# Eight small tables summed on TensorE, row sums of two steps moved forward, 14 unread products ahead of the first table

## The chip, the cores and the metric

One core of one Trainium2 chip. The metric is the device time of one execution in microseconds (us), the median over runs of the same kernel. PE is TensorE, DVE VectorE, ACT ScalarE, POOL GpSimd and SP SyncE.

## What is computed

A recommendation tower. 39 embedding tables (vocabularies of 1000 to 125000 rows, 64 wide) are looked up for a batch of 2048; each row found is summed over its 64 columns; all 741 products of two such sums, with 16 dense features, go through three layers:

```python
e = jnp.stack([tbl_0[ids[:, 0]], ..., tbl_38[ids[:, 38]]], axis=1)
s = jnp.sum(e, axis=-1)                       # (2048, 39)
z = s[:, _ROW] * s[:, _COL]                   # (2048, 741)
h = jnp.concatenate([z, dense_ctx], axis=1)
h = jnp.maximum(h @ W_top1 + b_top1, 0.0)     # 757 -> 512
h = jnp.maximum(h @ W_top2 + b_top2, 0.0)     # 512 -> 256
y = h @ W_top3                                # 256 -> 1
```

Only the sum of a row counts, so a table can be summed first and its sums looked up.

## The kernel before

The 29 small tables (1000 or 1250 rows) are packed into `NQ` = 9 groups q of up to four, 32 table rows to a partition: one "piece" of 128 x 2048 numbers (1 MB) per group. The ten larger tables are gathered row by row with indirect DMAs from POOL (`gather(g, slot)`, L472, two tiles of 128 batch rows per step g, ten gathers each), and five of them are for later steps streamed in and summed instead ("strips", L456, L564, L824).

**The lookup: 36 turns.** A turn n is a pair (q, h): group q and a quarter h of the batch (512 rows). `turns` runs h = 0 to 3 for q = 0 to 6 (turns 0 to 27), then (7, 0) and (8, 0) (turns 28 and 29, `FIRST_DONE` = 29), then the rest of groups 7 and 8. In a turn

- PE's `select_inputs` (L942, one product of 512 columns, 69 rows) makes for turn n + 2 what ACT's `one_hot` (L781) turns into a one-hot of the high digit;
- PE's `select` (L951, two products of 512 columns) picks from `table` the 32 sums of each sample's partition, in one of three banks (`SEL_RING`);
- DVE's `keep` (L593) leaves the one of 32 that the low digit names, in `kept` (six slots);
- two turns after a group's last, PE's `collect` (L960) adds the group's four `kept` up into lanes of `looked_ps`, four products of 32 columns in four column groups.

**The tables of sums.** A piece comes by SP's queue (`load_piece`, L405, six slots), in the order `STREAM`. Groups 0, 1, 2, 3, 5, 6 and 8 are summed by DVE (`sum_half`, L530, two halves of 16 rows each, at the turns in `ON_VECTOR`), groups 4 and 7 by ACT (`sum_rows`, L816, 32 rows one by one, spread over turns 5 to 13 and 15 to 25). DVE then splits the sums into a high and a low part (`split_sums`, L543 and L545) and spreads them over `table` (`place`, L553). It does so for group q one turn before the first turn of q, ahead of that turn's `keep`. `select` of a group's first turn waits for `table_made`.

**SP's queue.** Pieces and the low digits (`low_spread`, L423) alternate. Then w1 waits until the pieces in slots 3 and 4 are summed, w2 for slot 5, the first strips for slots 0, 1 and 2, the next for w1 and w2 to be split. Everything in SP's queue is in this order.

**Row sums of steps.** `row_sums(g, t)` (L599, DVE) sums the gathered rows of a step. Those of step 0 stand at turns 26 and 27 (`ROW_TURNS`), those of step g + 1 in `step(g)`. POOL's `gather(2)` waits for the sums of step 0, `gather(3)` for those of step 1.

**After the turns** DVE makes z of step 0 (L630), PE transposes it (L995), ACT and DVE split it into parts (L834, L638), and seven calls of `step` run the layers on PE (L1019) beside the strips and five late tables.

Of the kernel before, what the change touches and what calls it, by code (L numbers as in the profile page):

```python
# [31 lines left out]
P = 128  # L32
# [6 lines left out]
D = 64  # L39
# [14 lines left out]
QT = 4  # L54
# [8 lines left out]

ON_SCALAR = {4: (5, 9), 7: (15, 11)}
ON_VECTOR = {0: (1, 0), 1: (1, 1), 4: (2, 0), 5: (2, 1), 8: (3, 0), 9: (3, 1), 16: (5, 0), 17: (5, 1),
             20: (6, 0), 21: (6, 1), 24: (8, 0), 25: (8, 1)}
STREAM = (0, 1, 2, 4, 3, 7, 5, 6, 8)
ROW_TURNS = {26: (0, 0), 27: (0, 1)}
A_RING = 2
# [82 lines left out]
def build(nc, ids, ids_T, dense, tables, small_rows, stream_rows, coef, const, w1, w2, b2, w3, rows_of_2, out):  # L152
# [8 lines left out]
    with ExitStack() as ctx:  # L161
        def sb(name, shape, dt=f32):
            return ctx.enter_context(nc.sbuf_tensor(name, shape, dt))
# [22 lines left out]
        blocks = const_sb[:, 0:4 * NQ].rearrange("p (q j) -> p q j", j=4)  # L186
        fold = const_sb[:, 4 * NQ:4 * NQ + LANES]

        WINDOW, OWN = {}, {}  # L190
        for n, width in enumerate((3, 4, 1)):
            WINDOW[width] = 4 * NQ + LANES + n * 2 * (LANES + 2)
            OWN[width] = 4 * NQ + LANES + 3 * 2 * (LANES + 2) + n
        looked_T = sb("looked_T", [P, QB])
        piece = sb("piece", [P, PIECE_SLOTS, ROWS_PER_PIECE * D])
        sums = sb("sums", [P, NQ, SMALL_LOW])
        sum_parts = sb("sum_parts", [P, 2, 2, SMALL_LOW], f32r)
# [89 lines left out]
        coef_made = sem("coef_made")  # L287
        piece_summed, row_summed = sem("piece_summed"), sem("row_summed")
        strip_summed, strip_row_summed = sem("strip_summed"), sem("strip_row_summed")
# [22 lines left out]

        def summed_by_vector(n):

            return 2 * sum(q not in ON_SCALAR for q in STREAM[:n + 1])

        def summed_by_scalar(n):
            return SMALL_LOW * sum(q in ON_SCALAR for q in STREAM[:n + 1])

# [30 lines left out]

        def share(n, span, total):

            turn = n - span[0]
            if not 0 <= turn < span[1]:
                return range(0)
            return range(total * turn // span[1], total * (turn + 1) // span[1])

        def uses_of(g):
# [25 lines left out]
        def _(sp):  # L384
            def wait_summed(n):

                if STREAM[n] in ON_SCALAR:
                    sp.wait_ge(row_summed, summed_by_scalar(n))
                else:
                    sp.wait_ge(piece_summed, summed_by_vector(n))  # L390

# [100 lines left out]
        def _(dve):  # L492
# [42 lines left out]
            def split_sums(q):  # L535

                if q in ON_SCALAR:
                    dve.wait_ge(row_summed, summed_by_scalar(piece_of(q)))
                else:
                    dve.wait_ge(piece_summed, summed_by_vector(piece_of(q)))  # L540
                if q > 1:
                    dve.wait_ge(table_made, q - 1)
                nc.vector.tensor_copy(sum_parts[:, q % 2, 0, :], sums[:, q, :]).then_inc(sums_split, 1)  # L543
                dve.wait_ge(sums_split, 2 * q + 1)
                nc.vector.tensor_tensor(sum_parts[:, q % 2, 1, :], sums[:, q, :],  # L545
                                        sum_parts[:, q % 2, 0, :].bitcast(f32),
                                        ALU.subtract).then_inc(sums_split, 1)
# [128 lines left out]
            def step(g):  # L676
# [36 lines left out]
                kept_of(1, 2)  # L713
                row_sums(g + 1, 0)
                h1_low(g, 0)
                row_sums(g + 1, 1)
                kept_of(2, 3)
# [22 lines left out]
            second_digits()  # L740
            features_of(1)
            for half in range(2):
                sum_half(0, half)
            dve.wait_ge(const_in, 16)
            split_sums(0)
            place(0)
            second_digits_of_streamed()
            for n, (q, h) in enumerate(turns):
                ahead = q + 1
                if n in ON_VECTOR:  # L750
                    sum_half(*ON_VECTOR[n])
                if n <= FIRST_DONE and ahead < NQ and n == first_turn(ahead) - 1:
                    split_sums(ahead)
                    place(ahead)
                if n in ROW_TURNS:
                    row_sums(*ROW_TURNS[n])
                if n in W1_TURNS:
                    w1_low(n - W1_TURNS[0])
                keep(n, sel_banks[n % SEL_RING])
# [15 lines left out]
        def _(act):  # L775
# [33 lines left out]

            def sum_rows(q, rows_):  # L810

                slot = piece_of(q) % PIECE_SLOTS
                act.wait_ge(piece_in[slot], 16 * (piece_of(q) // PIECE_SLOTS + 1))
                for row in rows_:
                    there = piece[:, slot, row * D:(row + 1) * D]
                    nc.scalar.activation(there, there, ACT.Copy,  # L816
                                         accum_out=sums[:, q, row:row + 1]).then_inc(row_summed, 1)

# [93 lines left out]
            for n, (q, h) in enumerate(turns):  # L912
                one_hot(n, a_banks[n % A_RING])
                if 0 <= n - W1_HIGH_TURN < K1:
                    w1_high(n - W1_HIGH_TURN)
                if n == FIRST_DONE + 3:
                    copy_looked(0, LANES, FIRST_DONE + 1)
                for summed_group, span in ON_SCALAR.items():
                    rows_ = share(n, span, SMALL_LOW)
                    if rows_:  # L920
                        sum_rows(summed_group, rows_)
            place_looked(0, back_first, 0, NG, F, 1)
# [15 lines left out]
        def _(pe):  # L938
# [6 lines left out]
            def select(n, bank_):  # L945

                u, _ = units[n]
                count = unit_rows(u)
                for half in range(2):
                    part = table[:, u, half, 0:count] if u < NQ else stream_table[:, u - NQ, half, :]  # L950
                    last = nc.tensor.matmul(bank_[0:count, :], part, onehot[:, n % HOT_RING, :],  # L951
                                            start=(half == 0), stop=(half == 1))
                last.then_inc(sel_done, 1)

            def collect(n, group, first, last):
# [218 lines left out]
            for n in range(A_RING):  # L1174
                pe.wait_ge(featT_made, units[n][1] + 1)
                select_inputs(n, a_banks[n])
            for n, (q, h) in enumerate(turns):
                pe.wait_ge(onehot_made, n + 1)
# [12 lines left out]
                if n == first_turn(q):  # L1191
                    pe.wait_ge(table_made, q + 1)
                select(n, sel_banks[n % SEL_RING])
                if n == 2:
                    pe.wait_ge(const_in, 16)
# [57 lines left out]
def constants():  # L1253
# [7 lines left out]
    windows = np.zeros((P, 3, 2 * (LANES + 2)), np.float32)  # L1261
    own = np.zeros((P, 3), np.float32)
    for n, width in enumerate((3, 4, 1)):
        windows[row, n, ONE_AT + row % width] = 1
        own[:, n] = row // width
    return np.concatenate([blocks.reshape(P, -1), fold, windows.reshape(P, -1), own], axis=1)

# [44 lines left out]
```

## Time and profile before

| | us |
|---|---|
| median of 3 runs (235.46 to 243.28) | 235.81 |
| the profiled run | 236.71 |
| its span | 234.9 |
| PE busy in it | 188.9 (80%) |
| PEld busy (weight loads) | 148.3 (63%) |
| DVE busy | 143.2 (61%) |
| POOL busy | 126.3 (54%) |
| ACT busy | 112.5 (48%) |

The times of all rows are from the start of the span. A timeline row is: start, length, engine, line, operation, output<-input, shapes, count, and in brackets the idle time of the engine just before with what ended it.
### The profile page before, as it was taken

To read this page: it belongs to the slowest core of one execution; us is meant where nothing else is said; L and a number is where in the kernel's file an instruction comes from. 1 tells how busy PE (TensorE), PEld (TensorE's weight loads), DVE (VectorE), ACT (ScalarE), POOL (GpSimd) and SP (SyncE) were. 2 spreads that over 40 slices of the span, in tenths; PEclk is the share of its full clock that TensorE was granted. 3 is DMA by queue.
4 is the path that set the end of the run, shared out by engine and by line. 5 is a ranking of instruction groups with operands and counts; after the bars stand their busy time and mean duration, and the time that the engine had idled before them with its cause. 6 is when DMAs were issued, how large, how long until landed. Compare 5 with 4: busy or idle time off the path is not lost.

```text
span 234.9 us, 3442 instructions
## 1 busy us (share of the span) xinstructions
PE 188.9 (80%) x1160; PEld 148.3 (63%) x1160; DVE 143.2 (61%) x222; ACT 112.5 (48%) x512; POOL 126.3 (54%) x136
## 2 busy tenths in 40 slices
PE   0538489979959597989439688988889999999993
PEld 0415144335413267889339577778689889999882
DVE  2149866498985847888357649549825715425415
ACT  2083198597554245739453494377352331512420
POOL 3777777771057777677777746774750771000000
PEclk9999965796788979999967889999999999999999
DMA  5949999990493518569628891610110110000000
GB/s 137 295 158 315 338 341 392 350 303 14 138 345 140 162 22 277 179 175 338 250 40 307 321 388 26 209 24 15 26 28 0 20 28 11 3 0 0 3 0 1
DMA packets 12604, 35.93 MB, mean 153 GB/s; under 512 B 3245, under 2 KB 4639, under 8 KB 11436
## 3 DMA queue, kind: packets, MB, share of 16 engines
q1 hardware_dynamic: 8492, 31.52, 39.3%
q0 software_dynamic: 4096, 4.20, 7.8%
q8 instruction: 9, 0.15, 0.3%
q14 instruction: 7, 0.06, 0.1%
HBM read 35.63 MB, written 0.08 MB: 152 GB/s over the span
## 4 chain that ended last, share of the span: by engine, by line
PE 52%; DVE 17%; DMA 16%; ACT 8%; issue 5%; SPq 1%; DVEq 0%; ACTq 0%
PE h_ps L1019 20%; PE looked_ps L960 6%; DMA piece<-in_stream 6%; DVE strip_sums L564 5%; PE h_ps L951 5%; DMA piece<-in_small 4%; ACT piece L824 4%; DMA low_dram<-kept 4%; PE h_ps L1052 4%; PE zt_ps L995 3%; PE sel_ps L951 3%; PE a_ps L942 2%; DVE kept L593 2%; DMA kept<-in_ids_T 2%; DVE z L630 2%
## 5 line engine op out<-in xcount | busy, mean ns | idle before, releaser
L472 POOL DMA_INDIRECT rows<-in_tbl,ids_sb x128 | 125.5, 980 | 67.7 <-issue 37.2
L1019 PE MATMUL h_ps<-zt_hi,w_hi 128*128 128x256 f32 x168 | 48.1, 286 | 1.3 <-DVE zt_lo L638 1.3
L1019 PE MATMUL h_ps<-zt_hi,w_lo 128*128 128x256 f32 x168 | 47.6, 283 | 0.0
L1019 PE MATMUL h_ps<-zt_lo,w_hi 128*128 128x256 f32 x168 | 47.6, 283 | 0.0
L1019 PEld LDWEIGHTS h_ps<-zt_hi,w_hi 128*128 128x128 f32 x168 | 32.3, 192 | 2.9 <-issue 2.4
L1019 PEld LDWEIGHTS h_ps<-zt_lo,w_hi 128*128 128x128 f32 x168 | 32.3, 192 | 0.5
L1019 PEld LDWEIGHTS h_ps<-zt_hi,w_lo 128*128 128x128 f32 x168 | 32.2, 192 | 0.0
L824 ACT ACTIVATE piece<-piece 128x64 f32<-128x64 f32 x120 | 28.8, 248 | 6.9 <-DMA piece<-in_stream 6.9
L564 DVE TENSOR_REDUCE strip_sums<-piece 128x25 f32<-128x1600 f32 (+1 forms) x15 | 26.6, 1788 | 0.0
L653 DVE SCALAR_TENSOR_TENSOR h_lo<-h_ps,h_hi 128x512 fp32r<-128x512 f32 x14 | 9.6, 688 | 25.2 <-ACT h_hi L846 25.2
L942 PE MATMUL a_ps<-featT,coef_sb 69*128 69x512 f32 x26 | 14.5, 557 | 12.8 <-ACT onehot L781 10.1
L951 PE MATMUL h_ps<-onehot,table 128*96 128x512 f32 (+1 forms) x48 | 19.7, 499 | 5.1 <-DVE table L553 5.1
L824 ACT ACTIVATION_READ_ACCUMULATOR piece<-piece 128x1 f32 x120 | 23.2, 193 | 0.0
L593 DVE SCALAR_TENSOR_TENSOR kept<-low_spread,const_sb,h_ps 96x512 f32<-96x512 uint8 (+1 forms) x24 | 17.6, 738 | 7.6 <-PE h_ps L951 7.6
L942 PEld LDWEIGHTS a_ps<-featT,coef_sb 69*128 69x128 f32 x26 | 6.0, 233 | 25.2 <-ACT onehot L781 15.1
L1019 PE MATMUL h_ps<-h_hi,w_hi 128*128 128x256 f32 x52 | 17.1, 328 | 5.3 <-DVE h_lo L653 5.3
L530 DVE TENSOR_REDUCE sums<-piece 128x16 f32<-128x1024 f32 x14 | 16.8, 1208 | 7.3 <-DMA piece<-in_small 7.3
L834 ACT ACTIVATE zt_hi<-zt_ps 128x512 fp32r<-128x512 f32 x20 | 11.3, 595 | 20.6 <-PE zt_ps L995 20.6
L846 ACT ACTIVATE h_hi<-h_ps 128x512 fp32r<-128x512 f32 x14 | 8.3, 594 | 26.6 <-PE h_ps L1019 26.6
L781 ACT ACTIVATE onehot<-a_ps 128x512 fp32r<-128x512 f32 x26 | 15.3, 589 | 11.2 <-PE a_ps L942 11.1
L995 PE MATMUL zt_ps<-ident,z 128*128 128x128 f32 x80 | 12.7, 301 | 8.9 <-DVE z L630 3.3
L638 DVE TENSOR_TENSOR zt_lo<-zt_ps,zt_hi 128x512 fp32r<-128x512 f32 x20 | 13.2, 686 | 8.0 <-ACT zt_hi L834 8.0
(120 smaller groups left out, 349.9 us busy)
## 6 DMA issues: line engine op xcount, KB each, us to landing
piece<-in_small SPq DMA_DIRECT2D x9, 1024.0 KB, 14.2
piece<-in_stream SPq DMA_DIRECT2D x10, 800.0 KB, 6.3
piece<-in_stream SPq DMA_DIRECT2D x10, 768.0 KB, 6.9
rows<-in_tbl,ids_sb POOLq DMA_INDIRECT x128, 2.4
piece<-in_w SPq DMA_DIRECT2D x2, 768.0 KB, 9.2
low_spread<-low_dram SPq DMA_DIRECT2D x6, 192.0 KB, 8.9
low_spread<-low_dram SPq DMA_DIRECT2D x3, 256.0 KB, 17.5
piece<-in_w SPq DMA_DIRECT2D x1, 512.0 KB, 4.0
```

The lines of the kernel that those rows point to most:

```text
L472: nc.gpsimd.indirect_dma_start(out=rows[:, slot, t, f * D:(f + 1) * D], out_offset=None, in_=tables[f], in_offset=bass.IndirectOffsetOnAxi ...
L530: nc.vector.tensor_reduce(sums[:, q, now], piece[:, n % PIECE_SLOTS, :].rearrange("p (r d) -> p r d", d=D)[:, now, :], axis=AX.X, op=ALU.a ...
L564: nc.vector.tensor_reduce(strip_sums[:, i, first:last], piece[:, slot, 0:(last - first) * D].rearrange("p (r d) -> p r d", d=D), axis=AX.X ...
L593: nc.vector.scalar_tensor_tensor(out=kept[0:count, n % KEPT_RING, :], in0=spread, scalar=const_sb[0:count, own:own + 1], in1=bank_[0:count ...
L638: nc.vector.tensor_tensor(zt_lo[:, part], zt_banks[banks, c][:, :], zt_hi[:, part].bitcast(f32), ALU.subtract).then_inc(zt_lo_made, 1)
L781: nc.scalar.activation(onehot[:, n % HOT_RING, :], bank_[:, :], ACT.Relu).then_inc(onehot_made, 1)
L824: nc.scalar.activation(there, there, ACT.Copy, accum_out=strip_sums[:, i, first + row:first + row + 1]).then_inc(strip_row_summed, 1)
L942: nc.tensor.matmul(bank_[:, :], coef_sb[0:KF, u, :], featT[0:KF, h * QB:(h + 1) * QB], start=True, stop=True).then_inc(a_done, 1)
L951: last = nc.tensor.matmul(bank_[0:count, :], part, onehot[:, n % HOT_RING, :], start=(half == 0), stop=(half == 1))
L960: nc.tensor.matmul(looked_ps[group * LANES:(group + 1) * LANES, :], const_sb[0:count, start:start + LANES], kept[0:count, n % KEPT_RING, : ...
L995: last = nc.tensor.transpose(zt_banks[banks, c][:, (k * TT + t) * P:(k * TT + t + 1) * P], z[:, parity, t, (2 * c + k) * P:(2 * c + k + 1) ...
L1019: last = nc.tensor.matmul(out_ap, lhs[a][:, k, m * P:(m + 1) * P], rhs[b][:, k * NB:(k + 1) * NB], start=(k == 0 and (a, b) == terms[0]), ...
```

## The change

- Groups 1 to 8 (`ON_TENSOR`) are summed on PE. The host lays their pieces out anew: a partition holds one of two row parities and one of 64 columns d, and the free dimension runs over the row pairs and the 128 table partitions. `sum_on_tensor(q)` multiplies `pair_ones` (128 x 32, ones for the two halves of the partitions) with the piece in four products of 512 columns into four column groups of `zt_ps[0]`. ACT copies the bank to `sums_T` (`copy_sums`, two turns after by its own count), PE turns it with four transposes of 128 x 128 into `zt_ps[1]` (`turn_sums`, a turn after the sum), and DVE's `split_sums` reads it from there.
- The sum of group q stands at turn `tensor_turn(q)`: four turns ahead of the first turn of q (0, 4, 8, 12, 16, 20 for q = 1 to 6), 24 for q = 7, 25 for q = 8. `turn_sums(q)` waits for the copy and for the split of the group before.
- `sum_half` remains for group 0 only, `sum_rows` goes. `STREAM` is 0 to 8 in order; SP waits for a piece's sum on PE.
- `row_sums` of step 0 move from turns 26 and 27 to 10 and 11, those of step 1 from `step(0)` to turns 29 and 34.
- `second_digits_of_streamed` moves ahead of the sums of group 0.
- PE makes 14 products of the size of `select_inputs` (`WARM`), into a bank that nobody reads, behind the first two `select_inputs` and ahead of turn 0.

```diff
-ON_SCALAR = {4: (5, 9), 7: (15, 11)}
-ON_VECTOR = {0: (1, 0), 1: (1, 1), 4: (2, 0), 5: (2, 1), 8: (3, 0), 9: (3, 1), 16: (5, 0), 17: (5, 1),
-             20: (6, 0), 21: (6, 1), 24: (8, 0), 25: (8, 1)}
-STREAM = (0, 1, 2, 4, 3, 7, 5, 6, 8)
-ROW_TURNS = {26: (0, 0), 27: (0, 1)}
+ON_TENSOR = tuple(range(1, 9))
+STREAM = tuple(range(9))
+ROW_TURNS = {10: (0, 0), 11: (0, 1), 29: (1, 0), 34: (1, 1)}
+WARM = 14
...
+        def sums_of(q):
+            if q in ON_TENSOR:
+                return zt_ps[1][:, :].rearrange("p (b g r) -> p b g r", b=QT, g=QT)[:, :, :, 0:2]
+            return sums[:, q, :].rearrange("p (b g r) -> p b g r", b=QT, g=QT)
...
+        def tensor_turn(q):
+            return min(first_turn(q), FIRST_DONE - 1) - 4 + (q == NQ - 1)
...
             def split_sums(q):
-                if q in ON_SCALAR:
-                    dve.wait_ge(row_summed, summed_by_scalar(piece_of(q)))
+                if q in ON_TENSOR:
+                    dve.wait_ge(sums_turned, ON_TENSOR.index(q) + 1)
...
-                row_sums(g + 1, 0)
+                if (g + 1, 0) not in ROW_TURNS.values():
+                    row_sums(g + 1, 0)
...
+            second_digits_of_streamed()
             for half in range(2):
                 sum_half(0, half)
             dve.wait_ge(const_in, 16)
             split_sums(0)
             place(0)
-            second_digits_of_streamed()
             for n, (q, h) in enumerate(turns):
                 ahead = q + 1
-                if n in ON_VECTOR:
-                    sum_half(*ON_VECTOR[n])
...
+            def copy_sums(q):
+                count = ON_TENSOR.index(q) + 1
+                if count > 1:
+                    act.wait_ge(sums_turned, count - 1)
+                else:
+                    act.wait_ge(high_digits_made, 2)
+                act.wait_ge(tensor_summed, count)
+                nc.scalar.activation(sums_T[:, :], zt_ps[0][:, :], ACT.Copy).then_inc(sums_copied, 1)
...
+                for of in ON_TENSOR:
+                    if n == tensor_turn(of) + 2:
+                        copy_sums(of)
...
+            def sum_on_tensor(q):
+                n = piece_of(q)
+                pe.wait_ge(piece_in[n % PIECE_SLOTS], 16 * (n // PIECE_SLOTS + 1))
+                if ON_TENSOR.index(q) > 0:
+                    pe.wait_ge(sums_copied, ON_TENSOR.index(q))
+                for group in range(QT):
+                    last = nc.tensor.matmul(zt_ps[0][group * LANES:(group + 1) * LANES, :], pair_ones,
+                                            piece[:, n % PIECE_SLOTS, group * QB:(group + 1) * QB],
+                                            start=True, stop=True)
+                last.then_inc(tensor_summed, 1)
+
+            def turn_sums(q):
+                count = ON_TENSOR.index(q) + 1
+                pe.wait_ge(sums_copied, count)
+                if count > 1:
+                    pe.wait_ge(sums_split, 2 * ON_TENSOR[count - 2] + 2)
+                for b in range(QT):
+                    last = nc.tensor.transpose(zt_ps[1][:, b * P:(b + 1) * P], sums_T[:, b * P:(b + 1) * P],
+                                               ident[:, :])
+                last.then_inc(sums_turned, 1)
...
+            pe.wait_ge(featT_made, QUADS)
+            for _ in range(WARM):
+                nc.tensor.matmul(zt_ps[1][:, :], featT[0:KF, 0:P], featT[0:KF, 0:QB], start=True, stop=True)
             for n, (q, h) in enumerate(turns):
...
                 select(n, sel_banks[n % SEL_RING])
+                for of in ON_TENSOR:
+                    if n == tensor_turn(of):
...
+                        sum_on_tensor(of)
+                    if n == tensor_turn(of) + 1:
+                        turn_sums(of)
...
+        if q in ON_TENSOR:
+            by_digit = small[q].reshape(P, QT, QT, 2, D)
+            small[q] = by_digit.transpose(3, 4, 2, 1, 0).reshape(P, -1)
```

## Rows read from the trace of the kernel before

**Rows 1.** The page, section 2: granted TensorE clock in 40 slices of 5.87 us

```profile
PEclk9999965796788979999967889999999999999999
```

**Rows 2.** Busy us by stretch: stretch, length, PE, PEld, DVE, ACT, POOL, clock, DMA share, GB/s

```profile
29.90:44.80 14.90, 14.40 (x41) 6.31 (x41) 9.28 (x16) 11.88 (x71) 11.24 (x13) 0.54 1.03 373
44.80:56.00 11.20, 8.93 (x44) 4.20 (x40) 9.98 (x17) 9.92 (x56) 7.13 (x8) 0.94 0.72 220
```

**Rows 3.** The timeline of ACT from 14 to 76 us: feature copy, row sum, copy of looked_ps

```profile
14.56 0.60 ACT L807 ACTIVATE featT<-h_ps 69x512 fp32r<-69x512 f32 x1
...
28.52 0.26 ACT L816 ACTIVATE piece<-piece 128x64 f32<-128x64 f32 x1 [5.17 <-DMA piece<-in_small]
...
75.02 0.59 ACT L786 ACTIVATE looked_T<-looked_ps 32x512 f32<-32x512 f32 x1 [2.40 <-PE looked_ps L960]
```

**Rows 4.** The timeline of PE from 18 to 148 us

```profile
18.57 1.17 PE L951 MATMUL sel_ps<-onehot,table 128*96 128x512 f32 x2 [2.09 <-DVE table L553]
19.54 0.63 PE L942 MATMUL h_ps<-featT,coef_sb 69*128 69x512 f32 x1
...
20.82 0.63 PE L942 MATMUL a_ps<-featT,coef_sb 69*128 69x512 f32 x1
...
24.39 0.68 PE L951 MATMUL h_ps<-onehot,table 128*96 128x512 f32 x2 [0.39 <-DVE table L553]
...
29.88 0.50 PE L942 MATMUL a_ps<-featT,coef_sb 69*128 69x512 f32 x1 [3.13 <-ACT onehot L781]
...
35.53 1.94 PE L960 MATMUL looked_ps<-kept,const_sb 96*32 96x512 f32 x8
...
45.12 0.62 PE L951 MATMUL h_ps<-onehot,table 128*96 128x512 f32 x2
...
45.82 0.63 PE L951 MATMUL sel_ps<-onehot,table 128*96 128x512 f32 x2
...
47.48 0.67 PE L951 MATMUL h_ps<-onehot,table 128*96 128x512 f32 x2 [0.79 <-DVE table L553]
...
48.22 0.62 PE L951 MATMUL h_ps<-onehot,table 128*96 128x512 f32 x2
48.77 1.06 PE L960 MATMUL looked_ps<-kept,const_sb 96*32 96x512 f32 x8
...
50.10 0.62 PE L951 MATMUL sel_ps<-onehot,table 128*96 128x512 f32 x2
...
53.14 0.71 PE L951 MATMUL h_ps<-onehot,table 128*128 128x512 f32 x2 [1.48 <-DVE table L553]
...
65.95 0.69 PE L951 MATMUL h_ps<-onehot,table 128*128 128x512 f32 x2 [1.24 <-DVE table L553]
...
68.04 0.83 PE L951 MATMUL h_ps<-onehot,table 128*96 128x512 f32 x2 [1.16 <-DVE table L553]
...
82.61 1.94 PE L995 MATMUL zt_ps<-ident,z 128*128 128x128 f32 x8 [2.90 <-issue]
...
147.09 0.66 PE L995 MATMUL zt_ps<-ident,z 128*128 128x128 f32 x4 [0.42 <-DVE zt_lo L638]
```

**Rows 5.** The timeline of DVE from 45 to 80 us

```profile
45.88 0.74 DVE L593 SCALAR_TENSOR_TENSOR kept<-low_spread,const_sb,h_ps 96x512 f32<-96x512 uint8 x1 [1.79 <-PE h_ps L951]
46.55 0.17 DVE L543 CAST sum_parts<-sums 128x32 fp32r<-128x32 f32 x1
...
46.98 0.36 DVE L553 TENSOR_TENSOR table<-sum_parts,const_sb 128x192 fp32r<-128x192 f32 x1
...
63.56 0.81 DVE L599 TENSOR_REDUCE s<-rows 128x10 f32<-128x640 f32 x1
...
79.85 0.74 DVE L593 SCALAR_TENSOR_TENSOR kept<-low_spread,const_sb,h_ps 96x512 f32<-96x512 uint8 x1 [0.68 <-PE h_ps L951]
```

**Rows 6.** The chain that ended last, in order of time: start, us, what

```profile
108.95 7.35 DMA piece<-in_stream
```

**Rows 7.** The page, section 5: count, busy us, mean ns, idle before, releaser

```profile
L530 DVE TENSOR_REDUCE sums<-piece 128x16 f32<-128x1024 f32 x14 | 16.8, 1208 | 7.3 <-DMA piece<-in_small 7.3
```

More of the change, by code:

```diff
@@ L187, in build @@
         fold = const_sb[:, 4 * NQ:4 * NQ + LANES]
+        PAIR_ONES = 4 * NQ + LANES + 3 * 2 * (LANES + 2) + 3
+        pair_ones = const_sb[:, PAIR_ONES:PAIR_ONES + LANES]
         WINDOW, OWN = {}, {}
@@ L194, in build @@
         looked_T = sb("looked_T", [P, QB])
+        sums_T = looked_T
         piece = sb("piece", [P, PIECE_SLOTS, ROWS_PER_PIECE * D])
-        sums = sb("sums", [P, NQ, SMALL_LOW])
+        sums = sb("sums", [P, 1, SMALL_LOW])
         sum_parts = sb("sum_parts", [P, 2, 2, SMALL_LOW], f32r)
@@ L287, in build @@
         coef_made = sem("coef_made")
-        piece_summed, row_summed = sem("piece_summed"), sem("row_summed")
+        piece_summed, tensor_summed = sem("piece_summed"), sem("tensor_summed")
+        sums_copied, sums_turned = sem("sums_copied"), sem("sums_turned")
         strip_summed, strip_row_summed = sem("strip_summed"), sem("strip_row_summed")
@@ L311, in piece_of, with split_of @@
             return STREAM.index(q)
[L313 to L318, printed above, removed]
+        def sums_of(q):
+            if q in ON_TENSOR:
+                return zt_ps[1][:, :].rearrange("p (b g r) -> p b g r", b=QT, g=QT)[:, :, :, 0:2]
+            return sums[:, q, :].rearrange("p (b g r) -> p b g r", b=QT, g=QT)
+        def split_of(q, part):
+            return sum_parts[:, q % 2, part, :].rearrange("p (b g r) -> p b g r", b=QT, g=QT)
+        def tensor_turn(q):
+            return min(first_turn(q), FIRST_DONE - 1) - 4 + (q == NQ - 1)
         LAST = NQ - 2
@@ L349, in first_turn @@
             return [of for of, _ in turns].index(q)
[L351 to L356, printed above, removed]
         def uses_of(g):
@@ L385, in wait_summed @@
             def wait_summed(n):
-                if STREAM[n] in ON_SCALAR:
-                    sp.wait_ge(row_summed, summed_by_scalar(n))
+                if STREAM[n] in ON_TENSOR:
+                    sp.wait_ge(tensor_summed, ON_TENSOR.index(STREAM[n]) + 1)
                 else:
-                    sp.wait_ge(piece_summed, summed_by_vector(n))
+                    sp.wait_ge(piece_summed, 2)
             def wait_strip(strip):
@@ L535, in split_sums @@
             def split_sums(q):
-                if q in ON_SCALAR:
-                    dve.wait_ge(row_summed, summed_by_scalar(piece_of(q)))
+                if q in ON_TENSOR:
+                    dve.wait_ge(sums_turned, ON_TENSOR.index(q) + 1)
                 else:
-                    dve.wait_ge(piece_summed, summed_by_vector(piece_of(q)))
+                    dve.wait_ge(piece_summed, 2)
                 if q > 1:
                     dve.wait_ge(table_made, q - 1)
-                nc.vector.tensor_copy(sum_parts[:, q % 2, 0, :], sums[:, q, :]).then_inc(sums_split, 1)
+                nc.vector.tensor_copy(split_of(q, 0), sums_of(q)).then_inc(sums_split, 1)
                 dve.wait_ge(sums_split, 2 * q + 1)
-                nc.vector.tensor_tensor(sum_parts[:, q % 2, 1, :], sums[:, q, :],
-                                        sum_parts[:, q % 2, 0, :].bitcast(f32),
+                nc.vector.tensor_tensor(split_of(q, 1), sums_of(q), split_of(q, 0).bitcast(f32),
                                         ALU.subtract).then_inc(sums_split, 1)
@@ L713, in step @@
                 kept_of(1, 2)
-                row_sums(g + 1, 0)
+                if (g + 1, 0) not in ROW_TURNS.values():
+                    row_sums(g + 1, 0)
                 h1_low(g, 0)
-                row_sums(g + 1, 1)
+                if (g + 1, 1) not in ROW_TURNS.values():
+                    row_sums(g + 1, 1)
                 kept_of(2, 3)
@@ L808, in feature_copy @@
                                      ACT.Copy).then_inc(featT_made, 1)
[L810 to L817, printed above, removed]
+            def copy_sums(q):
[6 more added lines that the diff above has]
+                nc.scalar.activation(sums_T[:, :], zt_ps[0][:, :], ACT.Copy).then_inc(sums_copied, 1)
             def sum_strip_rows(i, rows_):
@@ L917, in _ @@
                     copy_looked(0, LANES, FIRST_DONE + 1)
[L918 to L921, printed above, removed]
+                for of in ON_TENSOR:
+                    if n == tensor_turn(of) + 2:
+                        copy_sums(of)
             place_looked(0, back_first, 0, NG, F, 1)
@@ L1193, in _ @@
                 select(n, sel_banks[n % SEL_RING])
+                for of in ON_TENSOR:
+                    if n == tensor_turn(of):
+                        if of == ON_TENSOR[0]:
+                            pe.wait_ge(featT_made, 2)
+                            pe.wait_ge(const_in, 16)
+                        sum_on_tensor(of)
+                    if n == tensor_turn(of) + 1:
+                        turn_sums(of)
                 if n == 2:
@@ L1262, in constants @@
     own = np.zeros((P, 3), np.float32)
+    pairs = np.repeat(np.eye(2, LANES, dtype=np.float32), D, axis=0)
     for n, width in enumerate((3, 4, 1)):
@@ L1265, in constants @@
         own[:, n] = row // width
-    return np.concatenate([blocks.reshape(P, -1), fold, windows.reshape(P, -1), own], axis=1)
+    return np.concatenate([blocks.reshape(P, -1), fold, windows.reshape(P, -1), own,
+                           pairs], axis=1)
 def kernel(**inputs):
```

## The prediction

> **What bounds the kernel now.** I read the 40 slices of the page first, for the granted clock of TensorE. After the first 90 us it is full but for a dip near 120 to 130; before that it falls and rises several times [rows 1]. Then I took the busy times by stretch. From 29.9 to 44.8 us PE is busy 14.40 of 14.90 us at a granted clock of 0.54, so at the lower of its two levels (1.2 GHz) nearly all the time. From 44.8 to 56.0 the clock is 0.94 (2.4 GHz nearly throughout) and the busiest engine is DVE, 9.98 of 11.20 us [rows 2]. So the stage in question, the 36 turns of the lookup, has three bounds one after another: late pieces, then a slow TensorE, then DVE. The timelines of the engines show each. ACT stands 5.17 us before its first row sum, because the fourth piece lands at 28.5 us [rows 3]. ACT makes the one-hots too, so PE stands 3.13 us before 29.88, and from there on it runs slow. In the fast stretch every fourth turn begins when DVE has placed the next table: PE waits 0.79 us before 47.48 [rows 4].
>
> The stage ends on DVE: the last `kept` (turn 35) starts at 79.85 [rows 5]. All that follows hangs on it: z, its transposes, the seven steps. The largest stall of the steps, the strip that ACT awaits until 116.3 (issued when DVE has summed another strip at 108.95 [rows 6]), starts from inside the steps and moves with them. So I work out when `kept` of turn 35 starts and leave the 155.05 us from there to 234.9 as they are.
>
> **Prices, in the order of the stage.**
>
> *The 14 unread products.* They start when the fourth feature copy is done, 14.56 + 0.60 = 15.2 us [rows 3]. They are of the size of `select_inputs` (69 rows, 512 columns). Three 512-column products take 19.54 to 20.82, 0.427 us each, the lower clock (1.2 GHz); a turn at the higher one takes 45.12 to 45.82, 0.70 for three, 0.23 each [rows 4]. So they cost 14 x 0.427 = 6.0 us, or 3.2 at full speed: PE is free at 21.2, or at 18.4. Before, PE worked without a break from 18.57 and its pace rose at about 24.3 [rows 4], 5.7 us later; the 14 products last about as long, so I take 21.2 and the full clock behind them. After the input product of turn 2, `select(0)` starts at 21.5 instead of 18.57: 2.9 late. What they buy is the pace from there: the turn before cost 1.28 here.
>
> *DVE loses its row sums of tables.* 12 of 14 reduces of 1.2 us go, 14.5 us [rows 7], and ACT loses its 64 rows with the wait of 5.17. Both leave the path: DVE then has four `kept` of 0.66 and one split and placing of 0.8 in a table, 3.5 us, and PE has more. The digits of the streamed tables move into the idle time in which DVE awaits the first piece (7.3 in [rows 7]); that cover holds, cost nothing.
>
> *PE gains per table* four products of 32 columns over the piece, in four column groups as in `collect`. The trace has no such sum, but it has the four `collect` of a table. Turn 17 to turn 18 with them between takes 48.22 to 50.10 = 1.88, 1.18 more than 0.70 [rows 4]. So 1.18 at full clock; slow, four `collect` take 1.94 against 1.06 [rows 4]. I take 1.18 (bounds 0.9 to 2.0). Then four transposes of 128x128: 0.66 with their drain at full clock, 0.97 for four of the eight that take 1.94 slow [rows 4]. I put 0.50, and 0.15 of waiting: the ACT copy of 128x512 takes 0.59, hand-overs besides [rows 3], and PE has one turn of 0.70 to cover it. Together 0.65 (bounds 0.4 to 1.2).
>
> The Trainium skill (TensorE: Matmul & The Clock Gate, Part 4: PE-mode transpose) gives about 275 ns for one such transpose in a kernel, as an estimate 1.1 us for four; this trace has them at 0.66 with the drain, and by the page's figure the sum would be 8 x 0.6 = 5 us higher.
>
> *A table's pitch at full clock.* Turn 16 to turn 18, with one `collect` group, takes 47.48 to 50.10 = 2.62. Turn 18 to turn 20 is, without DVE's sums, what 14 to 16 was: 45.12 to 47.48 = 2.36, set by `kept` (starts 0.76 after the select, 0.67 long), the split (0.43) and the placing on DVE [rows 4, 5]. The split now reads PSUM; no row prices that for 32 elements, I add 0.10 (bounds 0 to 0.3). Pitch: 2.62 + 1.18 + 0.65 - 0.10 (one refill less, as transposes and `collect` stand together) + 2.46 = 6.8 us. DVE's order keeps the split behind `kept` of the turn before, so the 0.8 us in which PE stands there stays. Before, the pitch from turn 16 to turn 20 was 5.7 (47.48 to 53.14), and the mean from turn 4 at 24.39 to turn 28 at 65.95, slow clock and late piece in it, 41.56/6 = 6.9 [rows 4]. So the change swaps a bound on DVE and a slow clock for a bound on a fast PE and wins 0.1 a table.
>
> *The row sums of steps 0 and 1* (two of each, 0.8 us) [rows 5] stand on DVE at turns 10, 11, 29 and 34, where it has 1 us and more free per turn of inserted products; nothing. Their gathers are done: of the 40 of both steps 13 + 8 are issued after 29.9 us [rows 2], so the 20 of step 0 are out by 31, and turn 11 comes after 38. In step 0 their absence saves nothing, as DVE there waits for PE's first layer. If that cover failed, 0.8 us each.
>
> *The walk.* Turn 4: 21.5 + 2.62 + 0.65 (no `collect` yet, a sum in its place) + 2.46 = 27.2. Piece 4 landed at 28.5 and is wanted by turn 8, at 34; no piece is late any more. Turn 24: 27.2 + 5 x 6.8 = 61.2. Here two tables stand close: the sum of table 8 is inserted at turn 25, so turn 26 is at 61.2 + 4.35 + 1.18 = 66.7. Its transposes wait for the split of table 7 (`sums_split`), which DVE makes behind `kept` of turn 26: 0.76 + 0.67 + 0.43 + 0.10 = 1.96, then 0.50 and 0.33 for the next input product: turn 27 at 69.5. Queued behind that wait on PE are the selects of turns 27 and 28, and behind those all of DVE. Turn 29 awaits `kept` 27, split and placing of table 8, 2.4: 71.9, against 68.04 [rows 4]. From there to `kept` of turn 35 took 11.8 us (68.04 to 79.85) [rows 4, 5], of which about 1.5 was the slow clock (0.9 in four `collect`, 0.6 in a turn). I take 10.3 (bounds 10.3 and 11.8): 82.2. That is 2.3 us later.
>
> **Forecast.** 234.9 + 2.3 = 237.2 us of span. The profiled run took 236.71 for its 234.9, 0.9 over the median of 235.81; on the median it is 235.8 + 2.3 = 238.1. Its own range is 234 to 241: the bounds of sum, transposes and PSUM read (about -0.6 to +1 a table over 6 tables) and 0 to 2.9 for the opening products.
>
> **Rivals.**
>
> *The clock falls again.* Before, it fell after PE's idle times of 3.13, 1.48 and 1.24 us [rows 4]. The change leaves 0.8 a table, 1.5 at turn 26 and about 1 at turn 28. Against it: from 44.8 to 51 it held with such gaps. If it falls, a table costs 4 x 1.28 + 1.94 + 1.94 + 0.97 + 0.3 = 10.3 instead of 6.8: one slow table 241.6, two 245.1. It makes the kernel slower by over 2% from 1.4 slow tables on.
>
> *PE hides the inserted products (the other side).* If sum and transposes are taken up by the waits that are there, a pitch is PE's bare work: 4 x 0.70 + 1.0 + 1.0 + 0.44 = 5.3, with refills 5.6. That is 1.2 x 6 = 7.2 less: 230.9. It decides from a pitch of 5.6 on. For it: PE stands up to 1.5 us before tables in the fast stretch. Against it: the order of DVE's split, which I read in the code.
>
> *The opening products run fast.* If the clock rises inside them, `select(0)` is at 18.7 to 20: 236.
>
> *The transposes cost 0.24 each,* as in the slow row, at full clock too: 4 us more, 242.
>
> **Chances.** Forecast with up to one slow table, and the fast opening: 0.46. Two or more slow tables 0.24, dear transposes or a dearer PSUM read 0.05: slower 0.29. Hidden products, or more of them hidden than I see: 0.25. A measurement can tell about 2%, 4.7 us: faster is below 231.1, slower above 240.5. The range takes in the hidden products and two slow tables: 229.5 to 245.5.
>
> **What would show it.** `select(0)` at 21 to 21.6; a pitch of `table` placings of 6.6 to 7 with a granted clock over 0.9 from 22 to 60 us; PE busiest in that stretch, DVE under 65%; a wait of PE for `sum_parts` of about 1.5 us near turn 26; `kept` 35 near 82; steps of the old length. Wrong if the placings come 5.6 apart (hidden), if three products take 1.28 us at 40 us (clock), or if the steps change their length by more than 1 us.

## The result

The changed kernel takes 241.28 us in the median (240.08 to 242.34, four runs), the kernel before 236.52 (235.46 to 243.28, the three runs shown and one more). The ratio is 1.0215 with a 95% interval of 1.0136 to 1.0294: slower, by 1.4 to 2.9%; whether by more than the 2% that the prediction set as its line stays open. 238.1 had been forecast, with a range of 229.5 to 245.5. The profiled run took 240.08 us, its span is 238.3; that of before was 234.9, so the two traces differ by 3.4 us.

The kernel before spreads widely, from 229 to 244 us over all its runs, and its granted clock over the span spreads with it (one run at 0.963 took 230.59 us, one at 0.906 took 238.31). A ratio with an interval compares only each kernel's runs within 1.5% of its fastest, which for the kernel before are its luckiest, and the medians are over all runs.

The page of the changed kernel, its clock in 40 slices of 5.96 us, against [rows 1]:

```profile
PEclk9999999999999997999976979999999999999999
```

And two stretches of the lookup, columns as in [rows 2]:

```profile
29.90:44.80 14.90, 13.26 (x74) 5.32 (x73) 9.22 (x18) 5.75 (x10) 11.24 (x13) 1.00 1.02 376
44.80:56.00 11.20, 10.29 (x58) 4.70 (x54) 5.45 (x12) 5.20 (x10) 8.46 (x10) 1.00 0.87 268
```

The slow stretch is gone: 1.00 where [rows 2] has 0.54. DVE's busy time from 44.8 to 56 has fallen from 9.98 to 5.45 us, and PE is now the busiest. Yet the stage is not shorter. The timeline of PE in the changed kernel, the opening first:

```profile
15.57 6.34 PE L1204 MATMUL zt_ps<-featT 69*128 69x512 f32 x14 [1.54 <-ACT featT L809]
...
22.13 1.05 PE L953 MATMUL sel_ps<-onehot,table 128*96 128x512 f32 x2
23.12 1.94 PE L964 MATMUL zt_ps<-piece,const_sb 128*32 128x512 f32 x8
...
26.43 0.90 PE L975 MATMUL zt_ps<-ident,looked_T 128*128 128x128 f32 x4
...
29.74 0.68 PE L953 MATMUL h_ps<-onehot,table 128*96 128x512 f32 x2 [0.78 <-DVE table L555]
```

`select` of turn 0 starts at 22.13 instead of 18.57 [rows 4], and the products behind it still go at the slow pace, 1.94 for the first sum; the pace rises near 26.5. Turn 4 starts at 29.74, against 24.39. Then one whole table, turns 12 to 16, and the places near turn 26:

```profile
43.23 0.68 PE L953 MATMUL sel_ps<-onehot,table 128*96 128x512 f32 x2 [0.82 <-DVE table L555]
43.83 1.06 PE L964 MATMUL zt_ps<-piece,const_sb 128*32 128x512 f32 x8
44.83 0.50 PE L944 MATMUL h_ps<-featT,coef_sb 69*128 69x512 f32 x1
45.16 0.63 PE L953 MATMUL h_ps<-onehot,table 128*96 128x512 f32 x2
45.68 0.66 PE L975 MATMUL zt_ps<-ident,looked_T 128*128 128x128 f32 x4
46.26 1.07 PE L984 MATMUL looked_ps<-kept,const_sb 96*32 96x512 f32 x8
...
47.60 0.63 PE L953 MATMUL h_ps<-onehot,table 128*96 128x512 f32 x2
...
49.98 0.68 PE L953 MATMUL h_ps<-onehot,table 128*96 128x512 f32 x2 [0.83 <-DVE table L555]
...
63.93 0.70 PE L953 MATMUL sel_ps<-onehot,table 128*128 128x512 f32 x2 [0.89 <-DVE table L555]
...
69.19 0.62 PE L953 MATMUL h_ps<-onehot,table 128*128 128x512 f32 x2
71.16 0.63 PE L975 MATMUL zt_ps<-ident,looked_T 128*128 128x128 f32 x4 [1.35 <-DVE sum_parts L548]
...
74.23 0.68 PE L953 MATMUL h_ps<-onehot,table 128*96 128x512 f32 x2 [0.82 <-DVE table L555]
```

A table takes 49.98 - 43.23 = 6.75 us: the sum 1.0, the transposes 0.58, `collect` 1.0, four turns, and 0.83 of standing before the table that DVE places. At turn 26 PE stands 1.35 us for the split of the table before. The end of the stage on DVE:

```profile
69.94 0.75 DVE L595 SCALAR_TENSOR_TENSOR kept<-low_spread,const_sb,h_ps 128x512 f32<-128x512 uint8 x1 [2.54 <-PE h_ps L953]
...
83.08 0.81 DVE L601 TENSOR_REDUCE s<-rows 128x10 f32<-128x640 f32 x1
83.81 1.43 DVE L595 SCALAR_TENSOR_TENSOR kept<-low_spread,const_sb,h_ps 96x512 f32<-96x512 uint8 x2
```

The last two `kept` stand in one row, so that of turn 35 starts at 83.81 + 0.67 = 84.5, 4.6 us after [rows 5]. From there to the end it is 153.8 us, 1.2 less than before. In the chain of the changed kernel (start, us, what) the strip that ACT awaits took 6.46 us where [rows 6] has 7.35:

```profile
113.04 6.46 DMA piece<-in_stream
```

### The profile page after: what moved, and what is told of

Its sections match the earlier page's. It is cut to its first block, busy times and chain, and to the rows that moved or that the text cites. A ratio compares the mean times of both kernels' runs of the same rounds, so it can differ in the third digit from the quotient of the medians.

```text
span 238.3 us, 3553 instructions
## 1 busy us (share of the span) xinstructions
PE 196.6 (82%) x1270; PEld 151.3 (64%) x1270; DVE 130.9 (55%) x210; ACT 102.7 (43%) x392; POOL 125.0 (52%) x136
## 4 chain that ended last, share of the span: by engine, by line
PE 58%; DVE 16%; DMA 10%; ACT 8%; issue 6%; SPq 0%; DVEq 0%; ACTq 0%
PE h_ps L1043 19%; PE looked_ps L984 6%; DMA piece<-in_stream 6%; DVE strip_sums L566 5%; DMA rows<-in_coef 4%; PE h_ps L953 4%; PE zt_ps L964 4%; ACT piece L827 4%; PE h_ps L1076 4%; PE sel_ps L953 3%; PE zt_ps L1019 3%; PE zt_ps L1204 3%; DVE z L632 2%; PE a_ps L944 2%; PE zt_ps L975 2%
## 5 line engine op out<-in xcount | busy, mean ns | idle before, releaser
L475 POOL DMA_INDIRECT rows<-in_tbl,ids_sb x128 | 124.2, 970 | 72.8 <-issue 37.2
L1019 PE MATMUL zt_ps<-ident,z 128*128 128x128 f32 x80 | 11.8, 286 | 9.1 <-DVE z L632 3.3
L953 PE MATMUL h_ps<-onehot,table 128*96 128x512 f32 (+1 forms) x48 | 15.8, 411 | 4.1 <-DVE table L555 4.1
L944 PE MATMUL a_ps<-featT,coef_sb 69*128 69x512 f32 x26 | 12.3, 475 | 8.1 <-ACT onehot L783 5.5
L1019 PEld LDWEIGHTS zt_ps<-ident,z 128*128 128x128 f32 x80 | 9.0, 144 | 11.2 <-DVE z L632 4.1
L595 DVE SCALAR_TENSOR_TENSOR kept<-low_spread,const_sb,sel_ps 96x512 f32<-96x512 uint8 (+1 forms) x12 | 8.9, 743 | 12.3 <-PE sel_ps L953 12.3
## 6 DMA issues: line engine op xcount, KB each, us to landing
piece<-in_w SPq DMA_DIRECT2D x2, 768.0 KB, 10.3
```

What stands on the lines that cost most here:

```text
L475: nc.gpsimd.indirect_dma_start(out=rows[:, slot, t, f * D:(f + 1) * D], out_offset=None, in_=tables[f], in_offset=bass.IndirectOffsetOnAxi ...
L595: nc.vector.scalar_tensor_tensor(out=kept[0:count, n % KEPT_RING, :], in0=spread, scalar=const_sb[0:count, own:own + 1], in1=bank_[0:count ...
L944: nc.tensor.matmul(bank_[:, :], coef_sb[0:KF, u, :], featT[0:KF, h * QB:(h + 1) * QB], start=True, stop=True).then_inc(a_done, 1)
L1019: last = nc.tensor.transpose(zt_banks[banks, c][:, (k * TT + t) * P:(k * TT + t + 1) * P], z[:, parity, t, (2 * c + k) * P:(2 * c + k + 1) ...
```

## The experiments

The measure of the stage is the start of `kept` of turn 35 in the profiled run, called its end below: 79.9 before, 84.5 changed. The medians of the kernel before beside the runs are 236.52, 236.83 and 236.16 us in the three rounds of measuring.

**Without the unread products.**

```diff
-WARM = 14
+WARM = 0
```

> The changed kernel without its 14 unread products. In the changed kernel they take 6.3 us (15.57 to 21.9), select of turn 0 starts at 22.13 instead of 18.57, and the pace is slow until 26.6. My theory: they buy nothing; without them select of turn 0 starts at 18.6 to 19, the pace rises some 6 us later as in the kernel before, turn 4 starts near 26.5 instead of 29.74, and the median falls by about 3 us, to 238. Rival: they are what brings the clock up and keeps it; without them the pace stays slow for one or two tables (3.5 us each), and the median is 241 to 248.

Measured: 237.44, 238.35 and 239.11 us, and one of 982.78 that says nothing of the kernel (median of the four 238.73, of the three 238.35). End of the stage at 80.7, 3.8 earlier. PE's timeline:

```profile
18.82 1.17 PE L953 MATMUL sel_ps<-onehot,table 128*96 128x512 f32 x2 [1.99 <-DVE table L555]
19.91 1.94 PE L964 MATMUL zt_ps<-piece,const_sb 128*32 128x512 f32 x8
...
22.38 0.63 PE L953 MATMUL h_ps<-onehot,table 128*96 128x512 f32 x2
...
25.86 0.67 PE L953 MATMUL h_ps<-onehot,table 128*96 128x512 f32 x2 [0.79 <-DVE table L555]
```

The pace is fast from 22.4 on, 3.6 us after `select(0)`, and turn 4 starts at 25.86 instead of 29.74. The granted clock over the span is 0.971 in this profile, as with the products. So they put `select(0)` back by 3.3 us and the end by 3.8, and the clock is no better for them; the rival fell.

**Twice as many unread products.**

```diff
-WARM = 14
+WARM = 28
```

> The changed kernel with 28 unread products of 69 rows instead of 14. If such products never raise the clock, all 28 take 0.43 us each, select of turn 0 starts 6 us later (28.1), the pace rises 3 to 5 us after that, and the kernel takes 246 to 247. If the clock only needs more time, it rises within them, near 25 to 27, and select of turn 0 starts at 25 to 26.5: 241 to 243.

Measured: 247.42 (246.65 and 248.19), end at 90.2.

```profile
16.13 12.31 PE L1204 MATMUL zt_ps<-featT 69*128 69x512 f32 x28 [1.54 <-ACT featT L809]
...
28.67 1.05 PE L953 MATMUL sel_ps<-onehot,table 128*96 128x512 f32 x2
29.65 1.94 PE L964 MATMUL zt_ps<-piece,const_sb 128*32 128x512 f32 x8
...
31.97 0.63 PE L953 MATMUL h_ps<-onehot,table 128*96 128x512 f32 x2
32.44 0.60 PE L975 MATMUL zt_ps<-ident,looked_T 128*128 128x128 f32 x4
```

12 us of products without a gap leave the clock at its lower level; it rises some 3 us after `select(0)` once more. So it is not time under load alone that brings it up here.

**Unread products of 128 rows.**

```diff
+            pe.wait_ge(onehot_made, 1)
...
-                nc.tensor.matmul(zt_ps[1][:, :], featT[0:KF, 0:P], featT[0:KF, 0:QB], start=True, stop=True)
+                nc.tensor.matmul(zt_ps[1][:, :], onehot[:, 0, 0:P], onehot[:, 0, :], start=True, stop=True)
```

> The changed kernel with 14 unread products that span all 128 rows of the array (the first one-hot against itself) in place of 69 rows of features. In all four profiles with the 14 products of 69 rows these ran at the slow pace to their end, and the pace rose only 2.5 to 4.5 us after select of turn 0 began, as it rises 3.4 to 5.7 us after it without them. Theory: it is the 69 rows that leave the clock where it is; with 128 rows the pace rises within the 14 products or at once behind them, turn 4 starts near 27 instead of 29.7 and the median falls by 2 us. Rival: products that follow no other work, whatever their rows, do not raise it, or the one-hot is too sparse: rise near 26 again, 241.

Measured: 240.74 (239.01 to 241.5; ratio to the kernel before 1.017, 1.0061 to 1.0279). End at 83.8.

```profile
17.14 6.31 PE L1205 MATMUL zt_ps<-onehot 128*128 128x512 f32 x14 [2.11 <-ACT onehot L783]
23.25 0.43 PE L944 MATMUL a_ps<-featT,coef_sb 69*128 69x512 f32 x1
23.52 0.63 PE L953 MATMUL sel_ps<-onehot,table 128*96 128x512 f32 x2
24.08 1.07 PE L964 MATMUL zt_ps<-piece,const_sb 128*32 128x512 f32 x8
...
29.00 0.67 PE L953 MATMUL h_ps<-onehot,table 128*96 128x512 f32 x2 [0.80 <-DVE table L555]
```

Here the pace is fast right behind the 14 products, with the first sum at 1.07. They started 1.6 us later (they wait for a one-hot, and the features came 1.0 later) and turn 4 is still 0.7 earlier; from `select(0)` to turn 4 it is 5.5 us, against 7.6 in the changed kernel and 6.4 and 6.9 in two more profiles with its opening. So the 128 rows did what the 69 did not, in this one profile; but the rise comes at their end, turn 4 is at 29.0 and not near 27, and what is gained behind them does not pay for their 6 us. The median's fall of 0.5 us is within the noise: as a gain the theory missed, as a reading of the clock it held.

**The kernel before with the 14 products.** The same loop with its wait, inserted after the first two `select_inputs`.

> The kernel before with the 14 unread products in the same place. Theory: select of turn 0 starts 3 us later and the slow stretch after 30 us comes all the same, since it follows from PE's wait for the fourth piece: 0 to 3 us slower, 236.5 to 239.5. Rival: the pace comes up earlier and holds, the slow stretch goes: 4 to 6 us faster, 231.

Measured: 236.4 (232.69 to 237.8), the runs of before beside it 236.83. No change that can be told in the median; the ratio of the best runs is 1.0266 (1.0142 to 1.0391). The profiled run, at 232.69 the fastest of four, had only a short slow stretch there, and its stage ended at 75.7:

```profile
29.90:44.80 14.90, 12.63 (x55) 5.76 (x47) 12.53 (x22) 14.57 (x86) 11.24 (x13) 0.89 1.02 361
```

The clock is 0.89 where [rows 2] has 0.54. The turns start later, so PE waits there 0.77 us for a one-hot and not 3.13, though the fourth piece came no sooner (29.8). The other three runs had clocks of 0.935 to 0.942 over the span against 0.963 of this one. How long the slow stretches of the kernel before are differs from run to run.

**Split and placing two turns ahead.**

```diff
-                if n <= FIRST_DONE and ahead < NQ and n == first_turn(ahead) - 1:
-                    split_sums(ahead)
-                    place(ahead)
+                for ahead in range(1, NQ):
+                    if n == first_turn(ahead) - 2:
+                        split_sums(ahead)
+                        place(ahead)
```

> The changed kernel with the split and placing of a table on DVE two turns ahead of its first turn instead of one. My theory: PE's wait of 0.8 us for each table (seven times) and the 1.35 us at the second transposes of turn 26 go, 5.6 + 1.35 = 7 us, to 234, and the pitch of tables falls from 6.75 to 5.9. Rival: something else of DVE or ACT is late next (kept, one-hots), the pitch stays over 6.4 and the median falls by under 2.5 us.

Measured: 235.28 (231.91 to 238.9; two of the four runs had clocks of 0.928 and 0.935, the other two 0.97), end at 76.9, 7.6 earlier. One table of PE, with no wait before it:

```profile
35.78 0.63 PE L954 MATMUL h_ps<-onehot,table 128*96 128x512 f32 x2
36.34 1.06 PE L965 MATMUL zt_ps<-piece,const_sb 128*32 128x512 f32 x8
...
41.51 0.63 PE L954 MATMUL sel_ps<-onehot,table 128*96 128x512 f32 x2
```

The pitch is 5.73 us. That is PE's bare work, and the 0.8 at each table and the 1.35 at turn 26 were what the walk said they were.

**The same edit on the kernel before.**

> The kernel before with only the split and placing of tables two turns ahead. Theory: DVE bounds there in the fast stretch and PE in the slow one, so the waits of PE before tables shrink by less than in the changed kernel: 1 to 4 us faster, 233 to 235.5. Rival: as in the changed kernel, 6 to 7 us: 230.

Measured: 236.14 (232.92 to 237.1), beside 236.83: 0.7 us less, not told from none. That is above the theory's range of 233 to 235.5 and far from the rival. The profiled run had slow stretches (0.927 over the span), and its stage ended at 77.8, 2.1 earlier.

**One column group of four.**

```diff
-                for group in range(QT):
+                for group in range(QT if q == ON_TENSOR[0] else 1):
                     last = nc.tensor.matmul(zt_ps[0][group * LANES:(group + 1) * LANES, :], pair_ones,
```

> The changed kernel with only one of the four products of a sum on TensorE from the second of these tables on (three quarters of the sums of seven tables are left out). Theory: the four column groups run side by side, so a sum's 1.0 us does not shrink and the median stays within 1 us of the changed kernel. Rival: the four add up, each 0.25 us, and seven tables save 0.75 each, 5 us, to 236.

Measured: 241.58 (240.42 to 244.5). The same, and so is the row:

```profile
36.36 1.04 PE L964 MATMUL zt_ps<-piece,const_sb 128*32 128x512 f32 x2
37.34 0.50 PE L944 MATMUL h_ps<-featT,coef_sb 69*128 69x512 f32 x1
```

The next product starts 0.98 us after it, against 1.00 with four. The column groups do run side by side.

**Row sums back in their old places.**

```diff
-ROW_TURNS = {10: (0, 0), 11: (0, 1), 29: (1, 0), 34: (1, 1)}
+ROW_TURNS = {26: (0, 0), 27: (0, 1)}
```

> The changed kernel with the row sums of steps 0 and 1 where they were (turns 26 and 27, and inside the first step). Theory: DVE stands 1 to 2.5 us ahead of kept in those turns, so it costs nothing either way: within 1 us of the changed kernel. Rival: the gathers of steps 2 and 3, which wait for these sums, come 20 us later and collide with the strips: 1 to 3 us slower; or, the other way, the early gathers are what delays pieces and strips: 1 to 3 us faster.

Measured: 242.48 (240.26 to 243.08), 1.2 over the changed kernel's median; the profiled spans are 238.5 and 238.3. Nothing that can be told apart. The end is at 83.5, 1.0 earlier, because the pace rose earlier in this profile; from turn 4 to the end it is 54.8 us, as in the changed kernel (54.7).

**Only two groups on TensorE, the rest of the change kept.** Groups 4 and 7 only; `sum_half` of the other six at the old turns of `ON_VECTOR`; row sums of step 0 at turns 13 and 14; `sums` and the waits on it are fitted to that.

```diff
-ON_TENSOR = tuple(range(1, 9))
+ON_TENSOR = (4, 7)
+ON_VECTOR = {0: (1, 0), 1: (1, 1), 4: (2, 0), 5: (2, 1), 8: (3, 0), 9: (3, 1), 16: (5, 0), 17: (5, 1),
+             20: (6, 0), 21: (6, 1), 24: (8, 0), 25: (8, 1)}
...
-ROW_TURNS = {10: (0, 0), 11: (0, 1), 29: (1, 0), 34: (1, 1)}
+ROW_TURNS = {13: (0, 0), 14: (0, 1), 29: (1, 0), 34: (1, 1)}
```

> The changed kernel with only groups 4 and 7 summed on TensorE and the other six on DVE at their old turns; the 14 unread products and the late split stay. Theory: the sums and transposes of six tables are what the change gives away: DVE bounds them at 5.7 us against 6.75 on PE, so 5 to 6 us less than the changed kernel, 235 to 236. Rival: the pitch is not the point and the opening products alone explain the loss: 240 to 241.

Measured: 238.69 (234.45 to 239.16), between the two expectations. End at 78.4, 6.1 earlier, as the theory has it. But in that profile 5.2 of the 6.1 us are lost behind the stage, which takes 159.0 us from its end (the changed kernel 153.8), 2.1 of them in the awaited strip (8.51 against 6.46). And the clock over the span is 0.928 to 0.935 in three of four runs and 0.963 in the one of 234.45, where the changed kernel had 0.957 to 0.972. The slow stretches are back, in the stage and behind it, and the median keeps 2.6 us. That less work on PE brings them back was not shown: the last kernel below has the same two groups on TensorE and runs at 0.955 to 0.977.

**Both edits together.** Early split and `WARM = 0`.

> The changed kernel with the earlier split of tables and without the unread products. Alone they moved kept of turn 35 from 84.5 to 76.9 and to 80.6. Theory: the two add up, kept of turn 35 starts at 73, and the median falls by about 10 us from 241.3 to 231 to 232, 2% below the kernel before. Rival: the pace of TensorE without the unread products is a matter of luck, and with denser turns or less dense ones it stays slow somewhere: 235 to 239.

Measured over 12 runs: 231.56 (229.68 to 233.06), against 236.83 for the kernel before beside it (17 runs, 230.59 to 244.08), 2.2% less by the medians; against the best runs of the kernel before the ratio is 0.9997 (0.9926 to 1.0069), so against those nothing is gained. End at 71.8. The stage gained 12.6 us on the changed kernel and the span only 8.0. PE's longest wait in step 1 shows where part of it went (first row this kernel, second the changed one). It ends behind the strip, whose transfer took 9.33 us here:

```profile
116.03 0.58 PE L1044 MATMUL h_ps<-h_hi,w_hi 128*128 128x256 f32 x1 [7.26 <-DVE h_lo L655]
123.76 0.58 PE L1043 MATMUL h_ps<-h_hi,w_hi 128*128 128x256 f32 x1 [4.35 <-DVE h_lo L655]
102.45 9.33 DMA piece<-in_stream
```

What makes the transfer longer was not tried.

**Early split, no unread products, two groups on TensorE.** Groups, `sum_half` and row sums as in the run with only two groups on TensorE, with the early split and `WARM = 0` of the last.

> As the kernel with the earlier split and no unread products, but only groups 4 and 7 (those of ScalarE before) are summed on TensorE, the other six on DVE again at their old turns; row sums of step 0 at turns 13 and 14. Theory: PE loses 1.8 us in six of eight tables, DVE bounds at 5.7 us a table, and what the change won (no wait of ScalarE for the fourth piece) stays: kept of turn 35 at 70 to 73, 228 to 231. Rival: with less work PE's pace falls to the slow one as in the kernel before from 30 to 45 us, kept of turn 35 at 76 to 80: 234 to 238.

Measured over six runs: 227.75 (226.28 to 229.74), 3.8% under the 236.83 of before and 5.6% under the changed kernel; the ratio to the best runs of before is 0.9848 (0.977 to 0.9925), faster even against those. End at 70.3. It is the fastest version found: its slowest run is faster than the fastest of before beside it. Of the 4.4 us by which its profiled span is under that of the last version (225.9 and 230.3), 1.5 lie in the stage and 2.9 behind it. A table whose sums DVE makes, 5.66 us from turn 20 to 24:

```profile
46.15 0.70 PE L958 MATMUL h_ps<-onehot,table 128*128 128x512 f32 x2 [1.15 <-DVE table L557]
...
51.81 0.59 PE L958 MATMUL sel_ps<-onehot,table 128*128 128x512 f32 x1 [1.44 <-DVE table L557]
```

## Why the prediction came out as it did

**The sign and most of the walk held, the size was low.** Forecast were +2.3 us; measured +3.4 in the span of the profiled runs and +4.8 in the medians. The median of 241.28 lies inside a range that is 16 us wide, and beyond the 240.5 from which on the prediction called the kernel slower, to which it gave 0.29. In the span the miss is two errors against each other: 2.3 us too few for the stage, 1.2 too many behind it; that they partly cancel is luck. The other 1.4 us come from the runs compared: the profiled run of the changed kernel is the fastest of its four. The median of before moves by a microsecond with the runs that are in it, so the steps are best held against the traces. The end of the stage moved by 4.6 us: 5.35 up to turn 4 (24.39 to 29.74), 1.3 from there to turn 28 (42.8 us against 41.6), then -0.4 to turn 29 and -1.6 from there to `kept` 35 (10.25 against 11.8).

- *The 14 products* were priced at 6.0 us from 15.2; they took 6.14 (to the next product) from 15.57, and `select(0)` started at 22.13, not 21.5. The price was right, the start 0.6 late.
- *"I take 21.2 and the full clock behind them."* This step failed. The pace rose near 26.5, 5 us later. The step was taken over from the kernel before, where the pace rose after 5.7 us of unbroken work, and counted the unread products as such work. In all seven profiles with such products of 69 rows, 14 or 28 of them, they ran at the slow pace to their end, and the rise came 2.5 to 4.5 us after `select(0)`; in the five without any it came 3.5 to 5.7 us after it. Some small help behind them is not excluded, but it is less than the 3.3 us by which they put `select(0)` back. Turn 4 was at 29.74, not 27.2: 0.6 us of that is the later `select(0)`, 1.9 the slow pace behind it, and together they are the whole miss at the end of the stage (84.5 against 82.2). When the pace rises is itself not fixed: two more kernels with the same opening (one product of a sum, row sums put back) had it about 1 and 1.8 us sooner, and both ended the stage at 83.5.
- *The pitch of 6.8 us.* Measured 6.74, 6.75, 6.75, 6.82 and 7.13 for turns 4 to 24, 34.19 in all against 34.0. Its parts held too: a turn with a sum in it takes 1.93 us (43.23 to 45.16), 1.23 more than 0.70 (1.18 taken), the transposes add 0.58 without a wait (0.65 taken with one), and PE stands 0.83. Reading PSUM cost nothing here: the first part of the split takes 0.18 us here and 0.17 from `sums` in [rows 5].

```profile
49.02 0.18 DVE L546 CAST sum_parts<-zt_ps 128x32 fp32r<-128x32 f32 x1
```

- *The transposes.* The Trainium skill (TensorE: Matmul & The Clock Gate, Part 4: PE-mode transpose) gives about 275 ns for a 128x128 bf16 transpose in a kernel, and as the length of one this trace agrees, for its f32 transposes too:

```profile
L975 PE MATMUL zt_ps<-ident,looked_T x32: 272/273/418, 26.4 to 71.5; 128*128 128x128 f32 x32
```

The three numbers behind x32 are the shortest, the median and the longest in ns. But four in a row overlap: they take 0.58 us from the first one's start to the next product's, 0.15 each. The prediction's estimate of 1.1 us for four, from the page's figure, added up lengths; its sum did not use it.

- *Turn 26.* `select` 26 at turn 24 + 5.26 (5.5 forecast), PE's wait for the split 1.35 (1.5), turn 27 2.68 later (2.8), turn 29 2.36 after that (2.4). From turn 29 to the end 10.25 (10.3). Right.
- *Row sums and digits at nothing.* The row sums held in the stage, by the run with them put back. The digits end at 13.5, in time that DVE stands idle before the first piece's sum at 15.49.
- *"Leave the 155.05 us as they are."* This step missed too, by the prediction's own sign (over 1 us): 153.8, with 0.9 us less for the awaited strip, and it pulled the other way, -1.2 us. In the other versions it is what takes gains back: 155.2 to 159.0 in the five that shorten the stage of the changed kernel by over 3 us. With the row sums put back it is 155.0 and the strip 7.55, but two kernels that have them moved stand at 155.9 and 156.2, so whether the moved row sums are the reason stays open.
- *The rival of a falling clock* did not come in the profiled run: the clock held at 1.00 from 29.9 to 80 us, over gaps of 0.8 and 1.35. One sum in it is off: from 238.1 the line of 240.5 is crossed by 0.7 slow tables at 3.5 us each, not by 1.4, so one slow table (241.6) belonged to the chance of slower, and not to the 0.46 of the forecast. *Hidden products* did not come either: a table takes 5.7 us only when the split is moved, which is the argument from DVE's order that stood against it. *The fast opening* went the other way.

**Where the expected gain went.** The change frees DVE of 14.5 us of sums and ACT of its row sums, and the stall of 5.17 us and the slow stretch behind it are gone in its trace. It pays with 1.6 us of PE work per table on the engine that then sets the pace, a wait per table that DVE's order keeps, and 6 us ahead of turn 0, of which 3.3 stand in the open (`select(0)` at 22.13 against 18.82 without them). The first two make a table as long as the mean of before (6.8 against 6.9), so the third decides, with the first sum and transposes at the slow pace behind it. Without the 14 products the stage ends at 80.7 against 79.9 before: about even, and no gain.

## What to carry to other kernels

Work that is moved from a busy engine to another counts in full when the other then has no gap left: the pitch is then the sum of its products (5.73 us here), and the next lever is the order of the small steps that it waits for (here splitting and placing a table one turn earlier gave 6 us, the move of 14 us of DVE work none). Move the pieces whose old place stalled something, and ask of each other piece what it gives: here two groups on TensorE beat eight, by 3.8 us in the medians. And products put in to raise the clock must be shown to raise it; a run without them costs one edit.

## What the runs showed of the hardware that was not expected

- 28 unbroken products of 512 columns and 69 rows, 12.3 us, ran at the lower clock (0.43 us each) to the end. 14 with 128 rows took 6.1 us, and the product after them ran at the higher. That the rows are the reason rests on one profile, in which the operand (a one-hot) and the start (1.6 us later) differ too; what in the work counts was not taken apart further.
- The kernel before varies from 229 to 244 us, with granted clocks of 0.963 to 0.90 over the span, as its slow stretches come and go; the four runs of the changed one stay within 240.08 to 242.34 at 0.957 to 0.972. By these figures a change that only steadied the clock would move a median, and hardly the best run; no run here isolates that.
- Four column groups of a 32-column product take the time of one: 1.00 against 0.98 us to the next product.
- A 128x128 f32 transpose was 0.27 us long (273 ns in the median), but four in a row took 0.58 us to the next product's start at the full clock.
